# s_spill kept row by row with its two halves side by side, loads in the order (row, tap), another order of phase A's vector work, and the even taps' sum in PSUM

### Which function is being tuned?

```python
# x: (8, 128, 128, 128) f32
# layer 0: 5 shifted copies of x, stacked; three depthwise convolutions; a 1x1; the shortcut
s = nnstacking(x)                                    # (B, 5*C, H, W)
y = conv(s, w1, 1x1) + conv(s, w2, 3x3, dilation 8) + conv(s, w3, 3x3, dilation 12)
x = conv(y, w4, 1x1) + b4 + x
# layer 1: two Mamba-2 blocks, one on the reversed sequence, then BatchNorm and a gate
o = einsum('bihw,io->bohw', x, lin1_w) + lin1_b
o = silu(dwconv3x3(o) + dw_b)                        # "block convolution", 9 taps
s = einsum('bcl,cd->bld', o.reshape(b, c, h*w), fc_in_w)          # DM = 32
y1 = mamba2(s, weights[0]); y2 = flip(mamba2(flip(s), weights[1]))
o = transpose((y1 + y2) @ fc_out_w)
g = sigmoid(conv4(batchnorm(o)) + conv4_b)
return g * x + x

def mamba2(u, ...):
    z, xBC, dt = split(u @ W_in)
    xs, Bm, Cm = split(silu(causal_dwconv1d(xBC, 4 taps)))
    dt = softplus(dt + dt_bias); dA = exp(-dt * exp(A_log))
    h = dA_t * h + dt_t * xs_t (x) B_t ;  y_t = h . C_t + D * xs_t    # scan over L = 16384
    return rmsnorm(y * silu(z)) * norm_w @ W_out
```

### What does the change do?

`s_spill` becomes (image, row, part, position) where it was (part, image, row, position), with 48 rows where it had 34 (the added rows are zeros: `fcdt` has 48 columns). A store takes 48 rows with both parts, so there are two a tile in place of four of 34 rows. A sequence load's partitions are ordered (row, tap) where they were (tap, row); the weights are laid out to match. In SyncE's step the sequence loads come first, and the stores of y come before those of `s`. In phase A VectorE adds the centre taps of the next channel ahead of its first evictions of this one. The block convolution's even sum, `chain[0]`, lies in PSUM bank 6; the exponents, which were there, go to bank 7, shared in turn with the scores and the transposed outputs, with the waits that this needs.

```diff
 DM, DI, DS, DC = 32, 64, 64, 4
 LP = L + 8
 PAD = DC - 1
-NS = DM + 2
+ND = DM + 2
+NS = 48
 
 SHIFTS = [(1, 0), (-1, 0), (0, 1), (0, -1), (0, 0)]
 EDGES = ((-8, 2, 0, 120, 0, 2), (-12, 2, 0, 116, 1, 1), (8, 3, 7, 120, 3, 2), (12, 3, 11, 116, 3, 1))
...
         s4_c = s4_d[:, 0:B * L].rearrange("c (p q) -> c p q", p=P)
         s4_t = s4_d[:, 0:B * L].rearrange("c (r m b w) -> b c r m w", r=RES, m=MB, b=B)
         e_d = nc.dram_tensor("edge_spill", (C, P * B * NE), F32, kind="Internal").ap()
-        s_t = nc.dram_tensor("s_spill", (2, B, NS, LP), F16, kind="Internal").ap()
-
-        s_win = [bass.AP(s_t.tensor, h * B * NS * LP, [[NS * LP, B], [1, DC], [LP, DM], [1, LP - DC]]) for h in range(2)]
+        s_t = nc.dram_tensor("s_spill", (B, NS, 2, LP), F16, kind="Internal").ap()
+
+        s_win = bass.AP(s_t.tensor, 0, [[NS * 2 * LP, B], [2 * LP, DM], [1, DC], [LP, 2], [1, LP - DC]])
 
 
         bank = [ctx.enter_context(nc.psum_tensor(f"bank{k}", [P, T], F32)) for k in range(3)]
...
         xz = four[:, 2 * T:4 * T].rearrange("p (m d k q) -> p m d k q", m=M, d=2, k=2)
         scores = four[:, 0:2 * T].rearrange("p (d x) -> p d x", d=2)[:, :, 0:M * CH]
         from_past = four[:, T:3 * T].rearrange("p (d x) -> p d x", d=2)[:, :, 0:M * DI].rearrange("p d (m q) -> p m d q", m=M)
-        conv_bank, misc_bank, ex_bank = bank[0], bank[1], bank[6]
+        conv_bank, misc_bank, ex_bank = bank[0], bank[1], bank[7]
         pb = bank[2:6]
 
 
...
         o1 = [wk([P, ROWS + 2, WP]) for k in range(2)]
         acc = [wk([P, T]) for k in range(2)]
         acc_odd = wk([P, T])
-        chain = [wk([P, T]) for k in range(2)]
+        chain = [bank[6][:], wk([P, T])]
         act1 = [wk([P, T]) for k in range(2)]
         s_sb = [wk([P, 2, T // 2], F16)[0:DS + NS] for k in range(2)]
 
...
             with nc.allow_non_contiguous_dma(reason="three zeros per row"):
                 for first, end in ((0, PAD), (PAD + L, LP)):
                     for h in range(2):
-                        sp.dma_start(s_t[h, :, :, first:end].rearrange("b r l -> r b l"),
+                        sp.dma_start(s_t[:, :, h, first:end].rearrange("b r l -> r b l"),
                                      zeros[:, 0:(end - first) * B].rearrange("r (b l) -> r b l", b=B)).then_inc(padded, 16)
 
             def load_channel(ch):
...
                 sp.sem_inc(passed, 1)
                 for d, first in enumerate((g.i * T, g.i * -T + ((NT - 1) * T + PAD))):
                     for h in range(2):
-                        sp.dma_start(s4[g.slot][d][:, h, :], s_win[h][g.b, :, :, bass.ds(first, T)]).then_inc(s4_loaded[g.slot], 16)
+                        sp.dma_start(s4[g.slot][d][:, h, :], s_win[g.b, :, :, h, bass.ds(first, T)]).then_inc(s4_loaded[g.slot], 16)
 
             def store_y(g):
                 sp.wait_ge(ynT_done, g.count())
...
                 sp.dma_start(y_d[g.b, DI:P, bass.ds(g.i * -T + (NT - 1) * T, T)], ynT[g.slot][DI:P, :]).then_inc(y_stored[g.slot], 16)
 
             def step(t, g):
+                if g and not (g.known and g.c > NT - 3):
+                    load_s4(g.back(-2))
                 u = t and t.on(1)
                 if u:
                     sp.wait_ge(x1_done, u.count())
...
                     sp.dma_start(x1_d[u.b, :, bass.ds(u.i * T, T)], x1[u.slot][:]).then_inc(x1_stored[u.slot], 16)
                 if t and (not t.known or t.c < NT):
                     load_y(t.next(1))
-                if g and not (g.known and g.c > NT - 3):
-                    load_s4(g.back(-2))
+                if g and g.on(1):
+                    store_y(g.on(1))
                 u = t and t.on(4)
                 if u:
                     sp.wait_ge(s_done, u.count())
...
                     sp.wait_ge(sl_done, u.count())
                     sp.sem_inc(passed, 1)
                     for k in range(2):
-                        for h in range(2):
-                            sp.dma_start(s_t[h, u.b, :, bass.ds(u.i * T + (PAD + k * T // 2), T // 2)], s_sb[u.slot][k * DS:k * DS + NS, h, :]).then_inc(s_stored[u.slot], 16)
+                        sp.dma_start(s_t[u.b, :, :, bass.ds(u.i * T + (PAD + k * T // 2), T // 2)], s_sb[u.slot][k * DS:k * DS + NS, :, :]).then_inc(s_stored[u.slot], 16)
                 if g and not t and not (g.known and g.c > NT - 3):
                     sp.wait_ge(o3_done, g.v * (2 * (B - 1)) + (g.c + 1) * (B - 1))
                     sp.sem_inc(passed, 1)
                     load_past(g.back(-2))
-                if g and g.on(1):
-                    store_y(g.on(1))
 
             def after(b):
 
                 for k in range(2):
-                    sp.wait_ge(s_stored[k], b * (32 * NT) + (32 * NT + DCREDIT))
+                    sp.wait_ge(s_stored[k], b * (16 * NT) + (16 * NT + DCREDIT))
                     sp.sem_inc(passed, 1)
                 sp.wait_ge(dtT_done, b + 1)
                 sp.sem_inc(passed, 1)
                 sp.wait_ge(padded, 64)
                 for h in range(2):
-                    sp.dma_start(dtc_h[:, h], s_t[h, b, DM:NS, PAD:PAD + L].rearrange("r (c t) -> c r t", t=P)).then_inc(dt_loaded, 16)
+                    sp.dma_start(dtc_h[:, h], s_t[b, DM:ND, h, PAD:PAD + L].rearrange("r (c t) -> c r t", t=P)).then_inc(dt_loaded, 16)
                 for c in range(2):
                     load_s4(Tile(b, b * NT, 0, c))
 
...
 
         @block.scalar
         def _(act):
-            act.wait_ge(w_in, 16 * 25)
+            act.wait_ge(w_in, 16 * 27)
             act.activation(nega[:], nega[:], ACT.Exp).then_inc(aprep, 1)
             act.wait_ge(pprep, 1)
             act.activation(cbias[:], bank[0][:, 0:1], ACT.Identity, bias=b4[:, 0:1]).then_inc(aprep, 1)
             act.wait_ge(pprep, 3)
-            act.activation(fcdt[:, DM:NS], bank[1][:, 0:2], ACT.Copy).then_inc(aprep, 1)
+            act.activation(fcdt[:, DM:ND], bank[1][:, 0:2], ACT.Copy).then_inc(aprep, 1)
             act.wait_ge(aprep, 3)
             act.wait_ge(ready, 1)
 
...
                 u = t.on(4)
                 if u:
                     act.wait_ge(fc_done, u.count())
-                    act.wait_ge(s_stored[u.slot], u.back(2).dma(4))
+                    act.wait_ge(s_stored[u.slot], u.back(2).dma(2))
                     act.activation(s_sb[u.slot][:, 0, :], misc_bank[0:DS + NS, 0:T // 2], ACT.Copy).then_inc(s_done, 1)
 
             def inputs(g, part):
...
 
         @block.vector
         def _(dve):
-            dve.wait_ge(w_in, 16 * 25)
+            dve.wait_ge(w_in, 16 * 27)
             dve.wait_ge(prep, 17)
             n_v = [0]
 
...
                     link(dve.tensor_copy(upto[d][k * CH:(k + 1) * CH, :], mask[k * CH:(k + 1) * CH, k * CH:(k + 1) * CH]))
                 link(dve.tensor_scalar(neg[d][:], upto[d][:].unsqueeze(1).to_broadcast([P, M, CH]), -1.0, 1e30, ALU.add, ALU.mult))
             dve.tensor_tensor(wtok[:, :, 0:DI], inw[:, :, 64:128], cw[:, :, 0:64], ALU.mult).then_inc(vprep, 1)
-            dve.tensor_copy(wtok[P - DM:P, 0, DI:P], inw[P - DM:P, 0, 0:DI]).then_inc(vprep, 1)
-            dve.tensor_copy(wtok[0:DM, 1, DI:P], inw[0:DM, 1, 0:DI]).then_inc(vprep, 1)
+            dve.tensor_copy(wtok[:, :, DI:P], now[:]).then_inc(vprep, 1)
+            dve.memset(fcdt[:, ND:NS], 0.0).then_inc(vprep, 1)
             dve.tensor_tensor(wbc[:], inw[:, :, 128:256], cw[:, :, 64:192], ALU.mult).then_inc(vprep, 1)
             n_v[0] += 4
             dve.wait_ge(vprep, n_v[0])
...
             dve.wait_ge(aprep, 3)
             dve.sem_inc(ready, 1)
 
-            def split(ch):
+            def centre_taps(ch):
 
                 mid = COFF.index(0) * TG
                 dve.wait_ge(ta_loaded[ch.slot], ch.dma())
...
                 dve.wait_ge(ta_added, ch.count(3, 2))
                 centre = traw[ch.slot][:, mid:mid + TG].rearrange("p (s m) -> p s m", m=MB)
                 dve.tensor_tensor(centre, centre, mid_t[:], ALU.add).then_inc(ta_added, 1)
+
+            def split(ch):
+
                 dve.wait_ge(xa_loaded[ch.slot], ch.dma())
                 dve.wait_ge(xh_done, ch.count())
                 dve.wait_ge(rows_done, ch.back(2).count())
...
 
             def finish(ch, after):
 
+                if after:
+                    centre_taps(after)
                 evict(ch, 0)
                 if after:
                     split(after)
                 evict(ch, 1)
                 evict_edges(ch)
 
+            centre_taps(Chan(0, 0))
             split(Chan(0, 0))
             with dve.Fori(0, C // 2 - 1) as v:
                 for k in range(2):
...
                 ins.then_inc(bt_done, 1)
                 pe.wait_ge(cs_done, g.count())
                 pe.wait_ge(m_done, g.back(1).count())
-                pe.wait_ge(ynT_done, g.back(2).count())
+                pe.wait_ge(l_done, g.count())
                 pe.sem_inc(passed, 1)
                 for m in range(M):
                     for d, p in QUARTERS:
...
```

(32 more changed lines are left out.)

### What did one profiled run look like?

One profiled execution on the slowest core, in us unless ns is written; L12 is line 12 of the kernel. 1 busy time (PEld: TensorE's weight loads), 2 busy tenths in 40 slices (PEclk: granted clock), 3 DMA queues, 4 the chain that ended last, 5 costly groups with the idle time before them and its releaser, 6 DMA issues.

```text
span 7556.8 us, 244251 instructions
## 1 busy us (share of the span) xinstructions
PE 5980.2 (79%) x89252; PEld 3275.1 (43%) x89252; DVE 5028.2 (67%) x8970; ACT 3591.4 (48%) x5626; POOL 2773.3 (37%) x3353
## 2 busy tenths in 40 slices
PE   7888888886668868886886886886888688799666
PEld 3333333333235535544553553554555355455322
DVE  3444444443559878886886986888789689666433
ACT  3444444442335545554554554554555455344355
POOL 0000000000126646654664664664566466355100
PEclk9999999998879989998998998998999899899888
DMA  6666666766645545554554554555555456455799
GB/s 228 262 260 264 264 262 262 264 261 215 170 119 152 149 126 142 149 153 116 149 154 113 150 152 109 158 154 129 141 149 155 114 150 155 138 175 172 285 426 415
DMA packets 818380, 1428.39 MB, mean 189 GB/s; under 512 B 87384, under 2 KB 517176, under 8 KB 759480
## 3 DMA queue, kind: packets, MB, share of 16 engines
q1 hardware_dynamic: 817976, 1423.42, 60.3%
HBM read 865.31 MB, written 557.85 MB: 188 GB/s over the span
## 4 chain that ended last, share of the span: by engine, by line
SPq 32%; PE 15%; issue 10%; DMA 9%; DVE 8%; ACT 1%; POOL 1%; DVEq 0%; POOLq 0%; ACTq 0%
SPq L527 13%; SPq L553 6%; DMA result<-arena 3%; SPq L514 2%; SPq L519 2%; DMA arena<-s_spill 2%; PE bank L1352 2%; DVE arena L1108 2%; SPq L516 2%; PE bank L1361 2%; DMA arena<-in_x 2%; DMA arena<-y_spill 1%; SPq L532 1%; SPq L533 1%; DVE arena L1025 1%
## 5 line engine op out<-in xcount | busy, mean ns | idle before, releaser
L1025 DVE SCALAR_TENSOR_TENSOR arena<-arena,dww 128x512 f32<-128x512 f32 x1792 | 1747.7, 1026 | 36.7 <-ACT arena L796 36.7
L1254 PE MATMUL bank<-arena 32*128 32x512 f16 x15360 | 967.5, 402 | 298.2 <-ACT arena L756 277.3
L969 DVE TENSOR_SCALAR arena<-bank 128x512 f32<-128x512 f32 x512 | 329.9, 686 | 1025.8 <-PE bank L1254 1025.8
L804 ACT ACTIVATE arena<-arena,dwb 128x512 f32<-128x512 f32 x256 | 184.8, 722 | 1357.4 <-DVE arena L1030 1357.4
L1254 PEld LDWEIGHTS bank<-arena 32*128 32x128 f16 x15360 | 395.5, 97 | 866.1 <-ACT arena L756 340.3
L696 POOL TENSOR_TENSOR arena<-arena 128x512 f32<-128x512 f32 x256 | 401.4, 1568 | 968.0 <-DVE arena L1120 968.0
L1352 PE MATMUL bank<-arena,wbc_h 128*64 128x512 f16 x3072 | 471.2, 450 | 313.7 <-DMA arena<-s_spill 275.2
L1108 DVE SCALAR_TENSOR_TENSOR arena<-arena,bank 128x64 f32<-128x64 f32 x2048 | 573.8, 280 | 151.9 <-PE bank L1401 86.8
L704 POOL TENSOR_TENSOR rs<-ssq,minus_half 128x8 f32<-128x8 f32 x256 | 496.2, 1938 | 438.8 <-DVE ssq L1134 438.8
L656 POOL MEMSET arena<- 128x780 f32 x2 | 1.5, 748 | 1777.0 <-SPq L508 1777.0
L756 ACT ACTIVATE arena<-bank 128x512 f32<-128x512 f32 x512 | 275.5, 589 | 546.6 <-PE bank L1254 546.6
(11 more groups left out here) (224 smaller groups left out, 12636.3 us busy)
## 6 DMA issues: line engine op xcount, KB each, us to landing
stack_spill<-arena SPq DMA_DIRECT2D x256, 1024.0 KB, 4.0
arena<-stack_spill SPq DMA_DIRECT2D x257, 512.0 KB
arena<-s_spill SPq DMA_DIRECT2D x1024, 128.0 KB
arena<-stack_spill SPq DMA_DIRECT2D x514, 192.0 KB
arena<-y_spill SPq DMA_DIRECT2D x72, 1024.0 KB, 9.7
arena<-center_spill SPq DMA_DIRECT2D x257, 256.0 KB
arena<-in_x SPq DMA_DIRECT2D x257, 256.0 KB
arena<-in_x_planes SPq DMA_DIRECT2D x128, 512.0 KB, 4.1
```

Of the source, the lines that this page charges most:

```text
L1025: dve.scalar_tensor_tensor(rows(acc_odd) if j == 7 else sum_j, block_source(u, j), dww[:, j:j + 1], sum_j, ALU.mult, ALU.add).then_inc(dw_ ...
L1254: ins = mm(bank[r][:], tw[g, j * TG:j * TG + 4 * MB], xx[g, bs, XB + COFF[j]:XB + COFF[j] + W], start=n == 0, stop=n == len(work) - 1)
```

### How fast was the old version?

| what | value |
|---|---|
| time, median of 3 runs | 7550.6 us |
| the profiled execution: time, span | 7558.56 us, 7556.8 us |
| busy share of the span: PE, DVE, ACT, POOL | 79%, 67%, 48%, 37% |
| 1400 to 1600 us (phase A): PE busy, granted clock, DMA share, GB/s | 166.3 us, 0.95, 0.70, 264 |
| 1862 to 2380 us (phase B, first image, no scan): PE busy, DVE busy, granted clock, DMA share | 361.4 us, 327.9 us, 0.84, 0.58 |
| 3540 to 3980 us (phase B, steady): PE busy, DVE busy, granted clock, DMA share | 378.1 us, 392.3 us, 0.95, 0.60 |
| 6500 to 6800 us (tail): PE busy, DVE busy, DMA share | 258.2 us, 191.4 us, 0.53 |
| L1025 (one tap of the block convolution): mean of all; seven in a row from 4015.90 us, GpSimd idle | 1.026 us; 0.68 us each |
| chain that ended last: DMA issues of SyncE's queue, PE, DVE | 32%, 15%, 8% |
| DMA share from 3700 to 3718 us in 40 slices of 0.45 us, in tenths | 9669323421997899999956999999632222222229 |

### What happened to the run time?

New time over old: 0.8951, so faster.

| | before | after |
|---|---|---|
| time, median | 7551.0 us (7550.34 to 7553.59) | 6758.27 us (6755.77 to 6764.82) |
| ratio | | 0.8951, 95% interval 0.8935 to 0.8966 |
| profiled execution: time, span | 7558.56 us, 7556.8 us | 6756.68 us, 6754.9 us |
| phase A, until GpSimd's wait for its end is over | 1777.0 us | 1403.8 us |
| first image (no scan), until the set-up of its scan | 414.3 us | 416.1 us |

What follows compares the result with a forecast made beforehand. It took VectorE's late centre taps to bound phase A and SyncE's held-up queue phase B, next VectorE and TensorE. The sum was 7550 - 300 - 360 - 60 - 30 = 6800 us, range 6600 to 7060 us.

Steps and rivals of the forecast that it cites:

- two main mechanisms: Phase A: ScalarE's table copy waits for VectorE's centre taps, 300 us; phase B: transfers hold up SyncE's queue, 360 us in all.
- a third step: Outside the two main gains: the first image gives some 60 us, the tail and the image ends 30 us.
- Phase A, 300 us expected: Centre taps earlier end ScalarE's and TensorE's waits: 266 us, and about 35 us more from the granted clock.
- The waiting: Phase A: TensorE stands still 2.2 us a channel, 266 us in all, which earlier centre taps remove.
- The clock: Phase A: the granted clock of 0.95 may rise once the gaps are gone, about 35 us more.
- Phase B, 360 us expected: A tile falls from 17.9 to 16.2 us as transfers spread and VectorE is relieved; 1.6 us less over 7 x 32 tiles.
- 2 to 3 tenths of DMA activity: Phase B's 40-slice strip: long stretches read as transfers on a few of the 16 engines, the queue held up behind.
- The even sum in PSUM: Phase B: four of VectorE's seven 1.026 us operations fall to 0.75 us each, last addition shorter: 1.5 us less.

### Why the time fell by 793 us, and where the forecast was right and wrong

The forecast was 6800 us, in a range of 6600 to 7060 us; 6758 us were measured. Its two main mechanisms held: VectorE's late centre taps held up phase A, and SyncE's queue, held up by transfers, set the length of a tile in phase B. Both were worth some 70 us more than forecast, and a third step, 90 us for the first image, the tail and the images' ends, failed. That the total came out only 42 us off is in part luck: these misses nearly cancel.

**Phase A, 300 us expected, 373 measured.** The step was: VectorE's centre taps came behind an eviction, ScalarE's copy waited for them, its eviction came late, and TensorE stood still 2.2 us a channel. With the taps first, TensorE's wait is gone, and phase A ends at 1403.8 us for 1777.0. The waiting was worth about what was forecast (266 us): idle time before the stacks' matmuls fell from 298 to 20 us. The clock was mis-sized. From 1000 to 1400 us the granted clock rose from 0.95 to 1.00, and those matmuls got shorter, from 402 to 375 ns each, 87 us in all; 35 were allowed for. In the kernel before, 60 matmuls that began right after a gap of 2.18 us, at 1022.8 us, took 5.11 us at a granted clock of 0.67, so part of them ran at the lower level, 1.2 GHz. The 60 behind an equal gap at 1009.7 us took 3.43 us at 1.00, the higher level: not every gap cost clock. Every kernel run here with the taps first ended phase A between 1403.8 and 1406.0 us, whatever else it had; the one with the old order at 1777.6 us. TensorE is now busy 198.7 of 200 us there.

**Phase B, 360 us expected, 431 measured (1.6 us a tile expected, 1.93 measured over 7 x 32 tiles).** The forecast's own terms do not quite fit: from 17.9 to 16.2 us a tile is 1.7 us, or 381 us, and it took 1.6. The main cause is SyncE's queue. Before, in the tile looked at, it issued for 14.7 of 17.9 us, 9.6 us of these for the sequence loads and the stores of s, and it waited for nothing from 3540 to 3980 us. So it set the tile's length, and TensorE waited 275 us for the loads. What held the issuing up was the sequence loads in the order (tap, row) together with the rest of the old transfers. The (row, tap) order alone, put into the kernel before, took 354 us off it (7650.6 to 7297.0 us). All transfers put back, with the rest new, cost 488 us on the same chip (6768.7 to 7256.3 us). The forecast read 2 to 3 tenths of DMA activity at some 90 GB/s as loads that lie on a few of the 16 engines. Putting (tap, row) back alone brought such a stretch back, and cost no time. The Trainium skill (DMA: Bandwidth & Descriptors, "Why a DMA increments its semaphore by 16 and not by 1") has the number of engines follow from the slowest dimension of both sides, as the largest number up to 16 that divides both. That gives 4 engines for 4 taps first and 16 for 32 rows first. By that rule, a quarter of the engines: the strip, at 2 tenths, agrees. How a backlog on few engines slows the issuing instruction itself no trace here shows; that it does is seen from the issue times.

Part of these 431 us is again the clock, for which the forecast had no term in phase B. The same 44926 matmuls of the seven images kept TensorE busy for 3446 us before and 3307 us now, at a granted clock of 0.91 and 0.95. With the (row, tap) order alone they took 3335 us at 0.94, with all transfers old and the rest new 3476 us at 0.90: the clock came back with the freed queue. How much of it reached the end is open.

**The forecast was wrong in which parts were needed.** It gave the gain to the loads' order, the 48 rows and the loads' early issue together. Undone one at a time, they cost nothing: 6749 us with (tap, row) back, 6744 us with 34 rows, 6757 us with the queue's old order, all on one chip, and 6758 and 6769 us for the changed kernel on two others. There is redundancy. The (row, tap) order frees the queue by itself. Without it, the queue's new order with two stores in place of four keeps nearly all of the gain (6785 us with 34 rows, 16 us more than the changed kernel beside it). With the loads in (tap, row), 34 rows and the queue's old order, but two stores, the time is 7071 us and TensorE waits 220 us. The 48 rows do something only where the loads are in (tap, row): there the queue waited for VectorE 82.3 us in 400 with 48 rows and 1.7 us with 34, and the median issue of a load was 599 and 724 ns. By the same rule of the Trainium skill 34 rows lie on 2 engines and 48 on 16; no strip here isolates the stores, so this stays unmeasured, but the issue times go the way it says. Two things were not run: 48 rows as the only new part of the transfers, which might free the queue too, and the new order with four stores. Why the queue's order is enough with slow loads is argued, not shown: the short stores of y and s then stand between the next tile's 1.5 MB and the sequence loads.

**The even sum in PSUM, 1.5 us of VectorE a tile expected.** Four taps went from 1.026 to 0.745 us and the last addition from a median of 1.415 to 0.686 us: 1.85 us a tile. GpSimd's product at L698 also got shorter, from 1.57 to 1.27 us. The Trainium skill (SBUF — State Buffer, "Who interferes with whom") says that a VectorE instruction with two SBUF inputs contends with a GpSimd instruction that reads SBUF, and that one with at most one SBUF input does not, outside VectorE's 2-port modes; the trace agrees, since the sum with one input in PSUM has a mean of 0.745 us and the odd taps kept 1.007. But only 0.6 us of the 1.85 reached the end: with the sum back in SBUF and the rest new an image took 575.7 us for some 557, 133 us in all (6890.4 to 6757.4 us on one chip). The likely reason, not tested by itself, is that TensorE now has the larger share of the path (49% of the chain that ended last). So the sum is worth 133 us of the images' 431, and what is left, about 295 us, is an estimate for the transfers on the chip of the first measurement. This share depends on the chip: with the sum in SBUF the transfers were worth 354 us on the chip where the kernel before takes 7651 us, and an estimated 208 us on the one where it takes 7471 us (7471 less phase A's 373 and less 6890). With the queue held up the sum had no such gain: with the transfers old and the rest new the kernel took 7256.3 us for 7650.6 on that chip, 394 us less, of which phase A's 373 leave an estimated 21 us for the sum.

**The first image, the tail and the images' ends, 90 us expected; first image 2 us longer, tail 1 us.** This step failed. The first image was called short of DMA like the others; but it has no sequence loads, its DMA share stayed (0.64 and 0.65) and so did TensorE's wait for the next tile (55.8 and 54.2 us over 300 us). Its queue issues a tile's loads only when x1 of the tile before is done, and stands still before that. The stores of s took 3.4 us of issuing before and 1.4 now, and the time went into waiting: the queue's wait for x1 over the first image rose from 62.5 to 148.1 us. The queue's timeline in the first image, before and then after (start, duration), shows a pause behind the stores in both:

```profile
2112.20 3.39 SPq L553 DMA_DIRECT2D s_spill<-arena  x4
2121.70 0.36 SPq L540 DMA_DIRECT2D x_spill<-arena  x1
```
```profile
1607.35 1.44 SPq L557 DMA_DIRECT2D s_spill<-arena  x2
1614.61 0.38 SPq L545 DMA_DIRECT2D x_spill<-arena  x1
```

In the tail TensorE was busy 380.7 of 400 us, and is 380.9 now: neither the queue nor VectorE set its end. The images' ends are inside the images' 431 us and were not measured apart; GpSimd's wait at the start of an image's scan hardly moved (377.8 and 374.7 us in seven).

### What carries over to other kernels?

Add up what the issuing queue does in one period before blaming an engine: a queue that waits for nothing is the bound, though the DMA engines are busy 60% of the time, and the strip of DMA activity hints at transfers that lie on few engines. Such a stretch alone proves no loss: here it came back at no cost. When a change has several mends for one cause, undo them together as well as one by one; singly they all look worthless. Time taken off one engine counts only once the bound above it is gone: the same sum in PSUM was worth 133 us with the queue free and, by an estimate across two runs, some 21 us with the queue held up.

### What did the runs show of the hardware?

- The kernel with the held-up queue differed by chip, the one without hardly: before, 7471 to 7651 us on four chips; after, 6758 and 6769 us on two. Why is open.
- Sequence loads in the order (tap, row) alone did not hold up the issuing (median issue 599 ns for 589). With stores of 34 rows beside them, in the same queue order, the median was 724 ns and the queue had 1.7 us of waiting left in 400; in the queue's old order as well the four loads of one tile took 6.4 us to issue, for 2.9.
- In phase A taking away TensorE's gaps of 2.2 us came with a granted clock of 1.00 in place of 0.95, worth 87 us of matmul time on top of 279 us of idle time. Over the seven images it rose from 0.91 to 0.95.
- Phase A moves 334 GB/s now for 263 before, at a DMA share of 0.91, without holding up TensorE.
